# Padding copies one a tile over four tiles, and the last batch's routing one tile later, in the second expert stage

## The diff under test

Three things move by tiles; no operation is added or dropped. The eight padding copies, four in a row on SyncE and four in a row on ScalarE ahead of tile 22, are issued one a tile on each of the two, ahead of tiles 19, 20, 21 and 22. The last batch's transposition and all that follows it, up to the tile table (`dve_tile_done`), stand one tile later. The last batch's sends start one tile later on GpSimd. The rows themselves (`dve_rows`, tile 7) stay.

```diff
+        PADS_FROM = HOOKED - 5
         def sp_between(eng, i):
-            if i == HOOKED - 2:
-                pads(eng, r1, range(0, E // 2))
+            if PADS_FROM <= i < PADS_FROM + E // 2:
+                pads(eng, r1, (i - PADS_FROM,))
         def pe_between(eng, i):
-            if i == 8:
+            if i == 9:
                 eng.wait_ge(s_x2, 2 * B)
                 pe_norm(eng, r1.norm, B - 1, xn_r, banks=(LATE_A, LATE_T))
-            if i == 9:
+            if i == 10:
                 pe_logits(eng, r1, B - 1)
-            if i == 12:
+            if i == 13:
                 pe_ranks(eng, r1, B - 1)
-            if i == 14:
+            if i == 15:
                 pe_total(eng, r1, r1.phases[1])
         def act_between(eng, i):
-            if i == 8:
+            if i == 9:
                 act_norm(eng, r1.norm, B - 1, LATE_A)
-            if i == 11:
+            if i == 12:
                 act_route(eng, r1, B - 1)
-            if i == HOOKED - 2:
-                pads(eng, r1, range(E // 2, E))
+            if PADS_FROM <= i < PADS_FROM + E // 2:
+                pads(eng, r1, (E // 2 + i - PADS_FROM,))
         def dve_between(eng, i):
             if i == 7:
                 dve_rows(eng, r1.norm, b, xn_r, lambda: all_sent(eng, r1, b - 1))
-            if i == 8:
+            if i == 9:
                 dve_norm_copy(eng, r1.norm, b, LATE_T)
...
-            if i == 15:
+            if i == 16:
                 dve_tile_counts(eng, r1, r1.phases[1])
-            if i == 16:
+            if i == 17:
                 dve_tile_places(eng, r1, r1.phases[1])
-            if i == 17:
+            if i == 18:
                 dve_tile_done(eng, r1, r1.phases[1])
-        SENDS_FROM = 12
+        SENDS_FROM = 13
```

More of the change, by code:

```diff
@@ L1449, in dve_between @@
                 dve_rows(eng, r1.norm, b, xn_r, lambda: all_sent(eng, r1, b - 1))
-            if i == 8:
+            if i == 9:
                 dve_norm_copy(eng, r1.norm, b, LATE_T)
-            if i == 10:
+            if i == 11:
                 dve_top2(eng, r1, b)
-            if i == 11:
+            if i == 12:
                 dve_onehots(eng, r1, b)
                 dve_counts(eng, r1, b)
-            if i == 12:
+            if i == 13:
                 dve_weights(eng, r1, b, xn_r)
-            if i == 13:
+            if i == 14:
                 dve_slots(eng, r1, b)
-            if i == 15:
+            if i == 16:
                 dve_tile_counts(eng, r1, r1.phases[1])
-            if i == 16:
+            if i == 17:
                 dve_tile_places(eng, r1, r1.phases[1])
-            if i == 17:
+            if i == 18:
                 dve_tile_done(eng, r1, r1.phases[1])
-        SENDS_FROM = 12
+        SENDS_FROM = 13
         def pool_between(eng, j):
```

## What the kernel has to compute

```python
def _L0_ffn_ref(x, Wg, W1, W2):
    xt = x.reshape(B * T, D)
    probs = jax.nn.softmax(xt @ Wg, axis=-1)
    topw, topi = jax.lax.top_k(probs, 2)
    topw = topw / jnp.sum(topw, axis=-1, keepdims=True)
    combine = jnp.sum(jax.nn.one_hot(topi, E) * topw[..., None], axis=1)
    h = jax.nn.relu(jnp.einsum('nd,edf->enf', xt, W1))
    y = jnp.einsum('enf,efd->end', h, W2)
    return jnp.einsum('ne,end->nd', combine, y).reshape(B, T, D)

x = L0_attn_X
x = x + 0.5 * _L0_ffn_ref(_layernorm(x), L0_ffn_Wg, L0_ffn_W1, L0_ffn_W2)
x = x + _L0_attn_ref(_layernorm(x), ...)      # 16 heads of 16
x = x + 0.5 * _L0_ffn_ref(_layernorm(x), L0_ffn_Wg, L0_ffn_W1, L0_ffn_W2)
```

## Where the time went without the edit

| of the profiled execution | |
|---|---|
| its own time / its span | 1307.84 us / 1305.8 us |
| PE busy over the span | 1154.9 us (88%) |
| PE busy, 1040 to 1060 us (granted clock 0.91) | 17.45 of 20 us |
| PE busy, 1100 to 1120 us (granted clock 0.94) | 15.12 of 20 us |
| PE busy, 1120 to 1200 us (granted clock 0.99 and 1.00) | 80.00 of 80 us |
| PE busy, 1250 to 1306 us | 36.12 of 56 us |
| GpSimd's output adds, 1020 to 1306 us, waiting for DMA / for VectorE's row indices | 80.3 us in 26 waits / 21.0 us in 11 waits |

### One profiled run, no edit

How to read it: one execution, slowest core, us unless ns; L and a number is a source line. 1 busy time by engine, 2 the same in 40 slices (tenths; PEclk the granted TensorE clock), 3 DMA queues, 4 the chain that set the end, 5 groups by cost and what they waited for, 6 DMA issues and landing times.

```text
span 1305.8 us, 27395 instructions
## 1 busy us (share of the span) xinstructions
PE 1154.9 (88%) x7418; PEld 873.8 (67%) x7419; DVE 773.7 (59%) x2255; ACT 531.0 (41%) x1011; POOL 419.8 (32%) x330
## 2 busy tenths in 40 slices
PE   5550999999958999999999999999998999999993
PEld 4440999999954445555464555545553799899993
DVE  7773444444434977777777676777773356344441
ACT  2110222222232275666656566665666322222220
POOL 3786554444431010030302103030202337344434
PEclk9999999999988699999999999999998999999997
DMA  7746999989955935443545545354413779899884
GB/s 254 227 147 253 253 236 232 230 227 229 234 102 114 173 56 114 80 124 61 128 83 87 125 82 132 66 122 75 79 51 132 200 196 233 237 230 232 224 223 48
DMA packets 139796, 206.70 MB, mean 158 GB/s; under 512 B 18480, under 2 KB 77872, under 8 KB 139056
## 3 DMA queue, kind: packets, MB, share of 16 engines
q1 hardware_dynamic: 105552, 158.29, 46.5%
q0 software_dynamic: 27744, 36.72, 14.9%
q10 hardware_dynamic: 6400, 10.51, 2.7%
HBM read 139.01 MB, written 68.32 MB: 159 GB/s over the span
## 4 chain that ended last, share of the span: by engine, by line
PE 49%; DVE 9%; ACT 5%; issue 4%; DMA 1%; POOLq 1%; ACTq 1%; POOL 0%; DVEq 0%; SPq 0%
PE ps L688 9%; PE ps L985 7%; PE ps L1005 7%; PE ps L700 7%; PE ps L949 7%; DVE mx L974 5%; PE ps L850 5%; ACT probs L992 2%; PE ps L1051 2%; PE ps L857 2%; ACT scratch L836 1%; PE ps L390 1%; PE ps L678 1%; DVE stats L319 1%; POOLq L781 1%
## 5 line engine op out<-in xcount | busy, mean ns | idle before, releaser
L974 DVE TENSOR_REDUCE mx<-ps 128x1 f32<-128x512 f32 x512 | 333.0, 684 | 130.7 <-PE ps L949 129.0
L992 ACT ACTIVATE probs<-ps 128x512 f32<-128x512 f32 x512 | 293.4, 602 | 209.7 <-PE ps L985 202.8
L949 PE MATMUL ps<-kst,qst 128*128 128x512 f32 x512 | 255.4, 512 | 8.5 <-DVE mx L974 6.1
L731 DVE SCALAR_TENSOR_TENSOR hidT_l<-ps,hidT_h 128x512 fp32r<-128x512 f32 x142 | 98.2, 692 | 245.8 <-ACT hidT_h L722 245.7
L985 PE MATMUL ps<-qst,kst 128*128 128x512 f32 x512 | 216.6, 426 | 7.1 <-ACT probs L992 6.5
L700 PE MATMUL ps<-w2h,hidT_h 128*128 x568 | 171.9, 303 | 0.3 <-DVE hidT_l L731 0.2
L722 ACT ACTIVATE hidT_h<-ps 128x512 fp32r<-128x512 f32 x142 | 84.9, 598 | 205.9 <-PE ps L688 205.9
L353 POOL TENSOR_TENSOR rstd<-veps,mhalf 128x4 f32<-128x4 f32 x24 | 25.4, 1057 | 437.7 <-DVE veps L328 437.6
L786 POOL DMA_INDIRECT out<-vs,tidx x71 | 110.9, 1562 | 160.6 <-DMA out<-vs,tidx 80.3
L700 PE MATMUL ps<-w2h,hidT_l 128*128 x568 | 160.4, 282 | 0.0
L700 PE MATMUL ps<-kst,hidT_h 128*128 x568 | 160.2, 282 | 0.0
(11 more groups left out here) (170 smaller groups left out, 1321.1 us busy)
## 6 DMA issues: line engine op xcount, KB each, us to landing
probs<-in_L_ffn_W SPq DMA_DIRECT2D x142, 512.0 KB, 4.6
parts<-xs_lists SPq DMA_DIRECT2D x142, 130.0 KB, 3.5
qst<-qk_parts SPq DMA_DIRECT2D x96, 128.0 KB, 4.3
kst<-qk_parts SPq DMA_DIRECT2D x90, 128.0 KB, 5.8
qk_parts<-parts SPq DMA_DIRECT2D x28, 256.0 KB
qk_parts<-part SPq DMA_DIRECT2D x28, 256.0 KB
x<-in_L_attn_X SPq DMA_DIRECT2D x8, 512.0 KB, 4.2
scratch<-in_L_ffn_W ACTq DMA_DIRECT2D x8, 512.0 KB, 5.1
```

The costliest lines, as they stand in the source:

```text
L731: nc.vector.scalar_tensor_tensor(hidT_l[:, w, :], ps[:, 2 + w, :], 0.0, hidT_h[:, w, :].bitcast(F32), ALU.max, ALU.subtract).then_inc(q.lo ...
L949: nc.tensor.matmul(ps[:, max_bank(U, s), :], qst[:, ubuf(U), pair, qt * P:(qt + 1) * P], kst[:, ubuf(U), 2 * pair + par, :], start=True, s ...
L974: nc.vector.tensor_reduce(mx[:, U % 2, col:col + 1], ps[:, max_bank(U, s), :], AXX, ALU.max).then_inc(s_red, 1)
L992: nc.scalar.activation(probs[:, (32 * U + s) % PSLOTS, :], ps[:, 4 + s % 2, :], ACT.Exp, scale=LOGIT_SCALE).then_inc(s_exp, 1)
```

## Forecast, written ahead of the run

TensorE was taken to set the pace of the second expert stage, interrupted at two places. Gains of 2.9 us (transposition) and 5.5 us (padding), about 8.5 us together, gave 1302 us, range 1294 to 1309.

## On the chip

Faster: a run takes 0.57% less time than it did.

The changed kernel took 1302.42 us (median of 21 runs, 1300.13 to 1306.63); the kernel before, run beside it, took 1310.03 us (1304.73 to 1314.44). The ratio is 0.9943 with a 95% interval of 0.9932 to 0.9954, so 7.5 us (6.0 to 8.9 us) are gone. The profiled execution of the changed kernel took 1305.16 us, with a span of 1303.4 us. That pair of spans differs by 2.4 us only, because in the profiled execution the second expert stage began 4.6 us later than in that of before (tile 0 at 1025.65 us against 1021.03 us), behind an attention stage that the change does not touch. So the stage is compared from tile 7 on, up to which both kernels take the same 24.86 us from tile 0.

A forecast was written before the change was run, and what follows sets the result against it.

The forecast's parts named there:

- The transposition one tile later: Last batch's transposition, second expert stage: 2.6 us wait and 1.3 us slow matmuls go, about 1 us returns; 2.9 us gained.
- The clock: Hidden-layer matmuls behind both waits run at the lower clock: 3.11 against 1.79 us, 1.3 us at each place.
- The padding: Copies ahead of tile 22: 4.9 us of waits and 1.3 us of lower clock, less 0.7 us left; 5.5 us go.
- The step that failed: At the padding: last copy goes out 3.3 us earlier against a last wait of 3.0, leaving at most about 1 us.
- SyncE keeps up: One copy a tile costs each queue about 1.2 us a tile, which the loads' lead of three tiles hides.
- The way to the other side: SyncE's three transfers per tile and tile 19's wait for counts delay loads; TensorE waits at a falling clock; 1317 us.
- It reaches the end: The sum of about 8.5 us reaches the kernel's end, since the tail of GpSimd's output adds behind TensorE moves too.

## Afterwards

### Why the prediction was right, and which term was mis-sized

**The main cause.** The kernel became 7.5 us faster (ratio 0.9943, 0.9932 to 0.9954) because TensorE, which sets the pace of the second expert stage, lost two interruptions: the one at the last batch's transposition gave 2.97 us (tiles 7 to 10: 17.30 to 14.33 us) and the one at the padding 3.48 us (tiles 21 to 26: 24.25 to 20.77 us). Between and behind these two places the tiles run as before. The forecast was 8.5 us, to 1302 us; 1302.42 us were measured. That the two times lie within 0.5 us of each other is partly luck: the kernel before took 1310.03 us beside the changed one and not the 1310.72 us that the forecast set out from, and the profiled executions show 6.70 us from tile 7 to the last add, 1.8 us less than forecast. The rest of the measured 7.5 us is within the interval (6.0 to 8.9 us) and not traced to a place.

**The transposition one tile later: right, 2.9 us forecast and 2.97 us in the trace.** TensorE's wait of 2.6 us for VectorE's rows went, the hidden layer behind it ran in 1.79 instead of 3.11 us, and, as forecast, about 1 us came back. The timeline of the changed kernel shows how:

```profile
1055.17 1.38 DVE L343 TENSOR_SCALAR scratch<-x,rstd,nmr 128x256 f32<-128x256 f32 x4
...
1056.47 0.68 DVE L731 SCALAR_TENSOR_TENSOR hidT_l<-ps,hidT_h 128x512 fp32r<-128x512 f32 x1
...
1057.29 0.38 PE L700 MATMUL ps<-w2h,hidT_h 128*128 x1 [1.18 <-DVE hidT_l L731]
...
1058.82 1.04 PE L359 MATMUL ps<-ident,scratch 128*128 128x128 f32 x8
```

VectorE makes the rows (L343) ahead of the low parts that the expert stage needs (L731). TensorE no longer waits for the rows themselves at the transposition (L359 has no wait), but 1.18 us for the low parts that queue up behind them. With the transposition moved alone, and the padding as before, the same stretch took 14.37 us and the kernel was about 2.2 us faster (ratio 0.9983, 0.9967 to 0.9999).

**The clock: right.** Both interruptions had cost more than their waits, since the granted clock fell behind them and sixteen matmuls took 3.11 us. Two stretches of the kernel before show the level (stretch; us, busy us and instructions of PE, PEld, DVE, ACT, POOL; granted clock, DMA share, GB/s):

```profile
1053.00:1056.00 3.00, 3.00 (x17) 3.00 (x16) 0.91 (x3) 0.67 (x2) 0.39 (x1) 0.50 0.52 106
1118.00:1121.00 3.00, 3.00 (x15) 3.00 (x15) 0.00 (x0) 0.37 (x1) 1.55 (x1) 0.50 0.85 230
```

TensorE was busy throughout at 0.50, the 1.2 GHz level, so each stretch of 3 us cost about 1.5 us (an estimate: half of it). With the change the clock stands at 1.00, the 2.4 GHz level, behind both places, and the same matmuls take 1.79 and 1.83 us. The Trainium skill, "TensorE: Matmul & The Clock Gate", Part 1 (The HAM clock gate), says that the clock has two levels and that a busy TensorE keeps the higher one. The trace agrees: the clock is 0.50 in these stretches and 1.00 from 1160 to 1200 us, where TensorE has no pause, and 3.11 us lie between 1.79 us and twice that, since the clock rose again before the sixteen were done.

**The padding: right in kind, too large in size.** Forecast were 5.5 us, with at most about 1 us of waiting left (0.7 us in the sum); TensorE still waited 2.9 us for list rows, and 3.48 us were gained. Over the undisturbed pace (five steps of 3.44 us) tiles 21 to 26 took 7.05 us before, where 6.2 were reckoned, and 3.57 us with the change, where 0.7 were. The step that failed set the 3.3 us by which the last copy goes out earlier against the last wait alone, 3.0 us. In the kernel before, the transpositions of tiles 21 to 24 are these (start us, us, the wait ahead of it in brackets):

```profile
1102.05 0.38 PE L678 MATMUL ps<-ident,parts 128*128 128x128 f32 x2
1107.52 0.41 PE L678 MATMUL ps<-ident,parts 128*128 128x128 f32 x2 [1.86 <-DMA parts<-xs_lists]
1111.15 0.41 PE L678 MATMUL ps<-ident,parts 128*128 128x128 f32 x2
1117.78 0.69 PE L678 MATMUL ps<-ident,parts 128*128 128x128 f32 x2 [3.00 <-DMA parts<-xs_lists]
```

Tiles 22 and 23 had already come 2.2 us late (5.47 + 3.63 us for two steps of 3.44), and the wait of 3.0 us was counted from that late arrival. With the first delay gone TensorE asks for tile 24 2.2 us sooner, so the copy had 3.0 + 2.2 us to make good. The 3.3 us themselves were about right: counted from tile 21's start, the last copy goes out 3.23 us later with the change and 6.85 us later before, so it is 3.62 us earlier. Its landing took 5.80 us instead of 5.34, and tile 24 starts 3.18 us earlier, which is most of the 3.48 us. Tiles 23 to 25 in the changed kernel:

```profile
1111.15 0.41 PE L678 MATMUL ps<-ident,parts 128*128 128x128 f32 x2 [0.41 <-DMA parts<-xs_lists]
1116.26 0.44 PE L678 MATMUL ps<-ident,parts 128*128 128x128 f32 x2 [1.49 <-DMA parts<-xs_lists]
1120.97 0.41 PE L678 MATMUL ps<-ident,parts 128*128 128x128 f32 x2 [1.05 <-DMA parts<-xs_lists]
```

Tile 24's rows are there 5.80 us (copy) + 1.06 us (to SyncE's next issue) + 2.46 us (load) after ScalarE's last issue at 1106.94 us, at 1116.26 us; from tile 22's start at 1107.15 us TensorE would have been ready at 1114.03 us, two steps of 3.44 us on. Tile 25 waits as well, since its load is issued only behind tile 24's (at 1116.43 us) and took 4.40 us. With ScalarE's copies issued one tile earlier still, the 2.9 us of waiting fell to 0.3 us, tiles 21 to 26 took 17.73 us and the kernel 1300.84 us (ratio to before 0.9928, 0.9909 to 0.9948). With the sends moved back to their old place the waits stayed (2.4 us). So the last copy's landing is shown to be what was left, and not the sends, which the change also moved and which landed some 1.8 us ahead of the copy. Nor does the load on the DMA engines by itself make TensorE wait, as their share was 0.99 from 1100 to 1125 us where the waiting was 0.3 us; whether the copy would land sooner on less busy engines was not tried.

**SyncE keeps up: right.** The way to the other side was that three transfers a tile, begun only when the counts are known, starve TensorE tile by tile. With the change, tiles 10 to 21 took 38.87 us, as before (38.86), though all four of SyncE's copies went out in that stretch (at 1088.28 to 1100.47 us); only tile 23's rows came late, by 0.41 us. With the padding copies spread alone the kernel was about 4.1 us faster (ratio 0.9969, 0.9953 to 0.9985).

**It reaches the end: right.** GpSimd's last adds run on for 23 us behind the last tile's transposition, 23.24 us before, 22.97 us with the change, and 23.18 to 23.28 us in the four kernels tried. The last add of the changed kernel:

```profile
1298.78 1.55 POOL L786 DMA_INDIRECT out<-vs,tidx  x1 [0.78 <-issue]
```

It starts 22.97 us behind the start of tile 70 at 1275.81 us, so what TensorE gains earlier is gained at the end. The reason given, that GpSimd's adds had caught up with VectorE, holds too: from 1120 us on GpSimd had still to wait for VectorE's row indices in 8 places, 11.5 us in all before and 7.1 us with the change.

**What stays open.** The shares of the two halves as medians (2.2 and 4.1 us, of 7.5) have intervals of up to 2.1 us on either side. In the profiled executions the lower clock behind a remaining wait cost 1.0 to 1.6 us on the next sixteen matmuls alone; how often it falls in the other executions is not known. The second expert stage began between 1019.56 and 1025.65 us in the six profiled executions, a spread as large as the gain, and what causes that ahead of the stage is open.

### What to carry to other kernels

Two waits of one engine in a row share a cadence: the second is measured from an arrival that the first made late, so when both causes are treated, add the first delay to the second before asking how much is left. Where a loop waits for the landing of several transfers, look for the last one alone, and count its issue, its landing and the load behind it against the time until its reader comes; the others need only be spread enough not to hold back the loop's own loads. A wait removed from the pace-setting engine may return as a shorter one behind another engine's queue, so look at what stands behind the moved work there.

### What the runs showed of the hardware

The last padding copy of 130 KB from DRAM to DRAM took 5.29 to 5.81 us to land in the four kernels in whose chain it stood, with the 16 DMA engines fully busy (shares of 0.98 and more while it was under way). The load of as many bytes issued right behind it took 2.1 to 2.6 us in the same four, at shares of 0.57 to 0.68, and the next one, behind a transfer of W1, 4.40 us with the change and 5.27 us with the copies spread alone, at shares of 0.93 and 0.94; one size of transfer has no one price. TensorE's granted clock fell to 0.50 behind TensorE's waits of 2.34, 2.55, 2.73, 3.00 and 3.84 us, and the next sixteen hidden-layer matmuls, some of them at 1.00 again, took 2.81, 3.11, 2.65, 3.11 and 3.42 us against 1.79. Behind the waits of 1.05, 1.18, 1.49, 1.55 and 1.86 us they took 1.79 to 1.83 us.
